# Windowed attention in a fused transformer kernel: the P·V matmuls spread over eight places of the array and four PSUM banks

### What is the reference?

```python
DIM, DEPTH, HEADS, DIM_HEAD, WINDOW = 128, 6, 16, 64, 32

def attn_layer(x, Wqkv, qs, ksc, Wo):
    q, k, v = split_heads(x @ Wqkv)              # 16 heads of 64
    q = l2norm(q) * qs
    k = l2norm(k) * ksc
    q, k = rotary with scale(q), with 1 / scale(k)
    out = local_attention(q, k, v)               # each window of 32 queries sees its own keys
    out = out.transpose(0, 2, 1, 3).reshape(b, n, HEADS * DIM_HEAD)   # and the window before
    return out @ Wo

for i in range(DEPTH):
    x = attn_layer(shift_tokens(x), Wqkv[i], q_scale[i], k_scale[i], Wo[i]) + x
    x = ffn_layer(shift_tokens(x), ln_g[i], ln_b[i], W1[i], b1[i], W2[i], b2[i]) + x
```

### Which lines change?

The loop of `attend` is put in another order and writes to other places. Before, a head with parity e wrote to partitions 64 e onwards, and the two groups of four pairs went to banks 5 and 6, so that the matmuls used four places of the array (four row groups, each with one column half). After, a row group (e, s) alternates between the two column halves (c0), with a head of its parity in each, so that eight places are used in turn, and each of the four row groups has a bank of its own: 0 and 1 for e=0, and 5 and 6 for e=1. Banks 0 and 1 are those of the scores and of the transposed probabilities, so TensorE waits for `centred` before `attend`, and for `aT_kept` before the transposes of the probabilities. The heads lie in `aT` in another order, and Wo is loaded in that order, by four transfers in place of one for each layer. The two ScalarE copies read two half banks each.

```diff
--- before.py
+++ after.py
@@ -257,12 +257,14 @@
             sp.dma_start(ov[:, TPB:, :], X[:, TPB + 2:2 * TPB + 2, :]).then_inc(sem("stored"), 16)
             sp.wait_ge(sem("stored"), 32)
 
-        AW = 4
+        AW = 7
 
         def load_attention_weights(sp, layer):
             i, s, of = layer % 2, sem("attn_weights%d" % (layer % 2)), layer % DEPTH
             sp.dma_start(wqkv[i][:, :], W["Wqkv"][of, :, :]).then_inc(s, 16)
-            sp.dma_start(wo[i][:, :, :], W["Wo"][of, :, :].rearrange("(c p) f -> p c f", p=P)).then_inc(s, 16)
+            rows = W["Wo"][of, :, :].rearrange("(a r d) f -> r d a f", r=4, d=DH)
+            for e, c0, r in ((0, 0, 0), (0, 1, 2), (1, 0, 3), (1, 1, 1)):
+                sp.dma_start(wo[i][DH * c0:DH * c0 + DH, 4 * e:4 * e + 4, :], rows[r]).then_inc(s, 16)
             sp.dma_start(qks[:, i, 0, :], W["q_scale"][of, :].partition_broadcast(P)).then_inc(s, 16)
             sp.dma_start(qks[:, i, 1, :], W["k_scale"][of, :].partition_broadcast(P)).then_inc(s, 16)
 
@@ -283,7 +285,7 @@
 
         S_BANK, PT_BANK = (0, 1), (0, 1)
         QK_BANK, V_BANK, GATE_BANK, UP_BANK = (2, 3, 4, 2), (3, 4), (2, 3, 4), (2, 3, 4)
-        OUT_BANK, TURN_BANK, WO_BANK, MIX_BANK, UNIT_BANK = (5, 6), (7, 5, 6, 7), 5, 6, 7
+        OUT_BANK, TURN_BANK, WO_BANK, MIX_BANK, UNIT_BANK = ((0, 1), (5, 6)), (7, 5, 6, 7), 5, 6, 7
         SHIFT_AT, ZN_AT = P, 2 * P
 
         def on(n):
@@ -373,28 +375,32 @@
 
             def attend(n, half):
 
-                for i in range(4):
-                    for blk in range(-1, 4):
-                        for x in range(2):
-                            s = half ^ x
-                            if blk % 2 != s or (blk < 0 and starts_batch(n)):
-                                continue
-                            p = 4 * x + i
-                            q0, q1 = max(WIN * blk, 0), min(WIN * blk + NWIN, P)
-                            for e in range(2):
-                                r0 = DH * e + WIN * s
-                                v = V[(n if blk >= 0 else n - 1) % 3]
-                                first = half == 0 and i == 0 and blk == min(
-                                    k for k in range(-1, 4) if k % 2 == s and not (k < 0 and starts_batch(n)))
-                                mm = pe.matmul(bank[OUT_BANK[x]][DH * e:DH * e + DH, P * i + q0:P * i + q1],
+
+                for i in range(6):
+                    for x in range(2):
+                        s = half ^ x
+                        blks = [blk for blk in range(-1, 4) if blk % 2 == s and not (blk < 0 and starts_batch(n))]
+                        if i >= 2 * len(blks):
+                            continue
+                        blk = blks[i // 2]
+                        q0, q1 = max(WIN * blk, 0), min(WIN * blk + NWIN, P)
+                        v = V[(n if blk >= 0 else n - 1) % 3]
+                        for e in range(2):
+                            r0 = DH * e + WIN * s
+                            for c0 in range(2):
+                                p = 4 * x + 2 * (i % 2) + (c0 ^ e)
+                                o0 = P * (i % 2)
+                                mm = pe.matmul(bank[OUT_BANK[e][x]][DH * c0:DH * c0 + DH, o0 + q0:o0 + q1],
                                                v[r0:r0 + WIN, blk // 2 % 2, p, :], pT[r0:r0 + WIN, p, q0:q1],
-                                               start=first, stop=half == 1, skip_group_check=True)
+                                               start=(half == 0 and i == 0), stop=half == 1, skip_group_check=True)
                 mm.then_inc(sem("attended" if half else "half_attended"), 1)
 
             def turn_p(n, i):
                 b = PT_BANK[i]
                 if i == 0:
                     pe.wait_ge(sem("normalised"), part(n, "normalised"))
+                    if on(n - 1):
+                        pe.wait_ge(sem("aT_kept"), part(n - 1, "aT_kept", 0))
                 for j in range(4):
                     p = 4 * i + j
                     mm = pe.transpose(bank[b][:, P * j:P * j + P], prob[:, P * p:P * p + P], ident[:, :])
@@ -422,8 +428,10 @@
                 if on(o):
                     pe.wait_ge(sem("pT_kept"), part(o, "pT_kept", 1))
                     pe.wait_ge(sem("v_kept"), part(o, "v_kept", 1))
-                    for i in range(2):
-                        refill(OUT_BANK[i], ("aT_kept", part(o, "aT_kept", i)))
+                    for b in OUT_BANK[1]:
+                        refill(b, ("aT_kept", part(o, "aT_kept", 1)))
+                    if on(t):
+                        pe.wait_ge(sem("centred"), part(t, "centred"))
                     attend(o, 0)
                 if on(k):
                     turn_qk(k, 0)
@@ -543,8 +551,9 @@
                 if on(o):
                     act.wait_ge(sem("attended"), part(o, "attended"))
                     for i in range(2):
-                        act.activation(aT[:, 4 * i:4 * i + 4, :], four(OUT_BANK[i]), ACT.Copy).then_inc(
-                            sem("aT_kept"), 1)
+                        b = OUT_BANK[i][0]
+                        act.activation(aT[:, 4 * i:4 * i + 4, :].rearrange("p (x i) q -> p x (i q)", x=2),
+                                       psum[:, b:b + 2, 0:2 * P], ACT.Copy).then_inc(sem("aT_kept"), 1)
                 if on(u):
                     square(u, 3)
                 if on(k):
```

### Where does the old version spend its time?

How to read it: one execution, slowest core, us unless ns; L and a number is a source line. 1 busy time by engine, 2 the same in 40 slices (tenths; PEclk the granted TensorE clock), 3 DMA queues, 4 the chain that set the end, 5 groups by cost and what they waited for, 6 DMA issues and landing times.

```text
span 4681.0 us, 163809 instructions
## 1 busy us (share of the span) xinstructions
PE 4192.2 (90%) x71997; PEld 2683.1 (57%) x71997; DVE 3295.7 (70%) x5612; ACT 2460.0 (53%) x4550; POOL 2673.9 (57%) x3554
## 2 busy tenths in 40 slices
PE   4999999999999999569999999999999996699975
PEld 2666666666666666436666666666666663333333
DVE  5877777777777776467777777777777754576744
ACT  2555555655555555135555555555555642266651
POOL 4766667767677676267667676776776761100000
PEclk9999999999999999789999999999999997599996
DMA  2000000000000000000000000000000000000000
GB/s 79 3 3 21 7 21 7 3 21 7 3 21 7 21 7 3 24 2 3 3 21 7 21 7 3 21 7 21 7 3 3 3 3 0 0 1 1 1 1 9
DMA packets 45593, 47.47 MB, mean 10 GB/s; under 512 B 18504, under 2 KB 41688, under 8 KB 43232
## 3 DMA queue, kind: packets, MB, share of 16 engines
q1 hardware_dynamic: 44896, 37.11, 2.7%
HBM read 36.05 MB, written 1.05 MB: 8 GB/s over the span
## 4 chain that ended last, share of the span: by engine, by line
PE 69%; DVE 16%; issue 7%; ACT 4%; POOL 2%; DVEq 1%; SPq 0%; POOLq 0%; DMA 0%; ACTq 0%
PE psum L324 8%; PE psum L335 8%; PE psum L346 7%; PE psum L407 7%; PE psum L389 6%; PE psum L371 5%; DVE turn L619 5%; PE psum L400 3%; PE psum L1136 3%; DVE den L664 3%; PE psum L479 3%; PE psum L486 3%; PE psum L496 3%; PE psum L1105 2%; PE psum L1124 2%
## 5 line engine op out<-in xcount | busy, mean ns | idle before, releaser
L619 DVE TENSOR_TENSOR turn<-psum,ropes 128x512 f32<-128x512 f32 x1536 | 939.8, 673 | 31.2 <-POOL qkr L722 18.1
L729 POOL TENSOR_TENSOR turn<-turn 128x1024 f32<-128x1024 f32 x384 | 903.3, 2374 | 12.2 <-DVE turn L619 12.2
L756 POOL TENSOR_TENSOR scratch<-scratch,rden 128x1024 f32<-128x1024 f32 x192 | 365.3, 1902 | 811.1 <-DVE rden L667 811.1
L324 PE MATMUL psum<-wqkv,xT 128*128 128x512 f32 x1536 | 774.5, 627 | 35.8 <-DVE turn L619 34.2
L515 ACT ACTIVATE sq<-psum 128x512 f32<-128x512 f32 x768 | 455.4, 593 | 608.9 <-PE psum L324 608.7
L722 POOL TENSOR_TENSOR qkr<-turn,rn 128x1024 f32<-128x1024 f32 x384 | 729.7, 1921 | 15.1
L389 PEld LDWEIGHTS psum<-scratch,V 32*64 32x64 f32 x29952 | 552.2, 133 | 194.9 <-issue 193.8
L389 PE MATMUL psum<-scratch,V 32*64 32x64 f32 (+1 forms) x29952 | 598.9, 223 | 17.7 <-issue 15.3
L634 DVE TENSOR_REDUCE nmax<-psum 128x16 f32<-128x1024 f32 x192 | 235.1, 1225 | 428.6 <-PE psum L371 428.2
L346 PEld LDWEIGHTS psum<-ident,qkr 128*128 128x128 f32 x3072 | 334.8, 143 | 350.0 <-ACT kT L524 159.5
L335 PE MATMUL psum<-wqkv,xT 128*64 128x512 f32 x1536 | 431.2, 641 | 102.1 <-DVE turn L619 102.0
(11 more groups left out here) (184 smaller groups left out, 6571.6 us busy)
## 6 DMA issues: line engine op xcount, KB each, us to landing
wqkv<-in_L_ffn_Wqkv_dram SPq DMA_DIRECT2D x12, 1536.0 KB, 6.4
wo<-in_L_ffn_Wo_dram SPq DMA_DIRECT2D x12, 512.0 KB, 7.4
w<-in_L_ffn_W_dram SPq DMA_DIRECT2D x12, 341.0 KB
w<-in_L_ffn_W_dram SPq DMA_DIRECT2D x12, 128.0 KB
rope<-in_shape_consts_dram SPq DMA_DIRECT2D x1, 1024.0 KB
X<-in_L_attn_x_dram SPq DMA_DIRECT2D x2, 512.0 KB
out_dram<-X SPq DMA_DIRECT2D x2, 512.0 KB, 4.0
b<-in_L_ffn_b_dram SPq DMA_DIRECT2D x48, 0.5 KB
```

The lines of the kernel that those rows point to most:

```text
L324: pe.matmul(bank[b][:, :], xT[:, n // TPB % 2, bass.ts(n % TPB, P)], wqkv[n // TILES % 2][:, INNER * w:INNER * w + INNER].rearrange("p (h ...
L619: e = dve.tensor_tensor(dst, src, tab.unsqueeze(1).broadcast_to([P, HEADS, RH]), ALU.mult)
L729: pool.tensor_tensor(t1, t1, turn2[:, w, :, :, :].rearrange("p a h d -> p (a h d)"), ALU.add).then_inc(sem("added"), 1)
L756: pool.tensor_tensor(pv, pv, bc(rden[:, :], NWIN), ALU.mult).then_inc(sem("normalised"), 1)
```

### How long did it take before?

| | |
|---|---|
| median of 3 runs | 4670.99 us (4665.63 to 4700.36) |
| the profiled execution, its own time | 4682.82 us |
| its span in the profile | 4681.0 us |
| mean granted TensorE clock | 0.95 of full speed |
| TensorE matmul busy | 4192.2 us (90%) |
| TensorE weight load busy | 2683.1 us (57%) |
| VectorE busy | 3295.7 us (70%) |
| ScalarE busy | 2460.0 us (53%) |
| GpSimd busy | 2673.9 us (57%) |
| P·V matmuls (`attend`), busy | 598.9 us in 29952 instructions, mean 223 ns |
| P·V weight loads, busy | 552.2 us, mean 133 ns |

### What was predicted before the run?

The prediction took VectorE's second rotation, ahead of the V projection, to bound what faster P·V could win: 95 steps x 0.3 us = 29 us, so 4671 - 29 = 4642 us, between 4600 and 4680.

### Did it help?

Slower: a run takes 1.5% more time than it did.

The changed kernel takes 4743.11 us (median of 4 runs, 4734.39 to 4765.26), against 4670.1 us for the kernel before in the same comparison: ratio 1.015, 95% interval 1.0094 to 1.0205. It is slower. The profiled execution has a span of 4732.6 us (before: 4681.0) and a mean granted TensorE clock of 0.931 (before: 0.95).

What follows compares the result with a forecast made beforehand.

Steps and rivals of the forecast that it cites:

- P·V gets faster, to about 0.9 us for each half: P·V in the macaron stage: eight places bring 1.48 us per half to about 0.9, saving 1.2 us for each step.
- Little of it reaches the end: V projection behind VectorE's second rotation: only 0.3 us per step can be won, 29 us over 95 steps.
- The new wait for the centred scores costs next to nothing: Before P·V: VectorE's centring instruction ends at 564.51 us and P·V starts at 564.69, so the wait costs next to nothing.
- The steps in which TensorE is already idle for VectorE gain nothing: Ahead of the V projection: TensorE already idles 97 times for 95.8 us, about half of 192 steps; gain there zero.
- That instructions arrive as fast as TensorE takes them: P·V's instruction supply: unstated assumption behind taking the scores' 10.3 ns for 80 loads, 0.82 us a half; no term.
- The named way to a slower end: Macaron steps: overlapping VectorE and GpSimd SBUF work and new waits add 0.3 us to 192 steps, 4729 us; slower 0.09.

### Why was the prediction wrong?

The prediction was 4642 us, between 4600 and 4680; the changed kernel took 4743.1 us. The main cause: TensorE's freed time turned into idle in the middle of a step, and after that idle the clock was granted at 1.2 GHz for the projections that follow, which are on the path. In 47 of 190 steps that ran at full clock before, the clock was at half after, and these steps alone are 101 us longer; all steps together are 72 us longer. The idle has two sources, a stall inside P·V, most likely a wait for the next block of instructions (40 of the 47 steps), and a wait for VectorE.

- **P·V gets faster, to about 0.9 us for each half, near the pace of the scores, which already use eight places: 0.6 us less for each half.** The direction is right, the size a quarter too large. Without a stall a half takes 0.93 us from first to last start against 1.37 us, and its weight loads are busy 1.03 us against 1.48 us: 0.44 us less for each half, 0.9 us for a step and not 1.2. P·V is busy 457 us instead of 599 us. As only 0.3 us of it was thought to reach the end, this did not spoil the sum.
- **Little of it reaches the end, since VectorE's second rotation stands right behind: 0.3 us in about half of the steps, 29 us in all.** Right where nothing stalls. Taken without the change's own parts, in the old kernel with some P·V matmuls left out (a half takes 0.94 instead of 1.37 us, nearly no stalls, no new waits): of the 107 steps in which TensorE had not been idle ahead of the first V projection 103 are at full clock and without a stall, and these are 0.28 us shorter in the median, 29.9 us in sum. In the changed kernel 100 steps at full clock and without a stall are 24 us shorter in sum, but the 107 steps that had something to win are together 49 us longer, since 42 of them stall.
- **The new wait for the centred scores costs next to nothing.** Nearly right: it is seen 12 times, at layer starts, and adds at most 13 us.
- **The steps in which TensorE is already idle for VectorE gain nothing.** This step failed. It held the price of more idle to be zero, but with TensorE idle longer the clock falls. Shown without any of the change's own parts: in the old kernel with some P·V matmuls left out, the 83 steps that were idle there before are 57.9 us longer, 38 of them newly at half clock, against none of the other 107. Half-clock stretches rise from 16 to 51 and the kernel takes 4696.0 us, ratio 1.0049 (1.0018 to 1.008), though it does less. Shown from the other side: with a repeated projection of about 1 us put between the halves of the changed kernel, the stretches fall from 59 to 20, and with that extra work the kernel takes 4725.4 us, not more than 4743.1. The Trainium skill, page "TensorE: Matmul & The Clock Gate", section "HAM oscillation — how this bites in real kernels", tells of matmul bursts that each start at the low clock because of the idle between them, there DMA waits of about 3 to 5 us; the trace agrees on the pattern and shows it behind a shorter idle, with 6.6 us at a granted clock of 0.50 right behind an idle of 1.29 us.
- **That instructions arrive as fast as TensorE takes them** was not said but assumed, by taking the scores' 10.3 ns for each pair over to P·V; the sum has no term for it. This is the other step that failed, and the larger one by the trace. In the changed kernel P·V stalls 76 times, 115 us, against 20 times, 20 us; every stall stands at the same place modulo 256 instructions and ends 1.2 to 1.5 us after a 16384-byte instruction packet has landed. At the typical stall the instruction after it starts some 3.9 us after the one 256 places before: two halves of P·V with a short transpose between them now want 328 instructions in about 2.5 us. With the fourth projection moved between the halves, so that the same instructions are asked for more slowly, the stalls fall to 29 and the time to 4698.1 us, ratio to the old kernel 1.0046 (1.0017 to 1.0075). That is 45 of the 73 us. The Trainium skill, page "Runtime: NRT & Kernel Launch", section "Instruction fetch mechanics", tells of blocks of 16 KiB and 256 instructions and calls the cost of crossing into one "mostly hidden"; the block size agrees with the trace, the hiding does not hold here (0.5 to 2.9 us at the stalls, 1.5 us in the median).
- **The named way to a slower end, VectorE's and GpSimd's work falling on top of each other and new waits biting in all steps (4729 us),** came near the time with the wrong reason. If collisions had cost the time, these engines would be busy for longer, but over the whole kernel VectorE is busy 3246.8 us against 3295.7 before, and GpSimd 2677.4 against 2673.9. With the new waits, shared banks and Wo loads all kept and only the order of P·V back to four places, the kernel takes 4701.8 us, ratio 1.0058 (1.0034 to 1.0082).

What stays open: how the rest splits exactly. The version without most stalls stays 26 us above the kernel before, the old kernel with less P·V 23 us; these are alike, and in both the extra stretches at half clock are the only large difference found; but that they are the same loss was not isolated. In the order with four places, whose steps are 31 us longer in sum than those of the kernel before, 62 steps with a stall at full clock hold 17 us of it, 10 steps newly at half clock 22 us, 12 steps at half clock in both 15 us, and 104 clean steps give 19 us back; what the shared banks and new waits add in between was not taken apart. That the stalls are waits for code is read from their place and from the packets' landing, and not from a run in which the code came sooner. That dense P·V does not by itself lower the clock rests on the repeated projection and on the moved one, where 84 steps with P·V as dense, no stall and no idle for VectorE to begin with hold no new half-clock stretch. With half of the scores left out in both kernels the changed one was still 79 us slower, so the loss does not hang on the scores' instructions.

### What carries over to other kernels?

Before making TensorE faster in one place, ask what it will wait for next: if the answer is another engine, the freed time is idle, and idle in front of matmuls that are on the path can cost more than it gives, through the clock. Price a change of the matmul rate also in instructions: many small matmuls in one run of code can outpace the supply, as they seem to do here, which shows as "issue" idle inside a loop without waits; putting long matmuls among the short ones spaces them out at no cost in instructions. Look at the mean time of matmul lines that the change did not touch: here it was the clock that made them grow.

### What did the runs show of the hardware?

- Code came in 568 packets of 16384 bytes, for TensorE's 143994 weight loads and matmuls, which make 562 blocks of 256; a packet took 1.08 us in the median (0.88 to 1.48), and a stalled instruction started 1.2 to 1.6 us after the landing. All stalls of the kernel before and after lie at one place modulo 256. In the median they last 0.94 us before and 1.50 us after, and the 256 instructions ahead of them had run in 2.9 and 2.2 us.
- In the changed kernel's P·V, all 41 block edges stalled at which the 256 instructions ahead had run in under 2.3 us, and 26 of the 184 at which they had taken over 4 us. In the scores, at 5.2 ns for each instruction (256 in 1.32 us), 8 edges with a block run in under 2.3 us ahead of them had no stall; long matmuls stand on both sides of them. So neither the rate in one loop nor that over one block decides it alone.
- Idle of 1.29 us inside P·V was followed by 6.6 us at half clock, and in the 40 steps with a stall and a new half-clock stretch the step grew by 2.02 us in the median. Of 76 stalls 35 were followed by no fall of the clock within 3 us, so the fall is not certain in any one step.
- P·V with matmuls of 32 rows by 64 columns ran 17.3 ns apart from start to start with four places of the array in turn, and 11.7 ns with eight (1.37 and 0.93 us for 79 distances); with the new banks and four places at a time, the other four in a second pass, 15.7 ns.
